# Fourth attention of a transformer block kernel: mask added to the scores by TensorE, maxima and subtraction from PSUM, another order of work on TensorE and ScalarE

**Profiler page.** One profiled execution on the slowest core, in us unless ns is written; L12 is line 12 of the kernel. 1 busy time (PEld: TensorE's weight loads), 2 busy tenths in 40 slices (PEclk: granted clock), 3 DMA queues, 4 the chain that ended last, 5 costly groups with the idle time before them and its releaser, 6 DMA issues. The chain is left out here.

```text
span 1207.9 us, 21125 instructions
## 1 busy us (share of the span) xinstructions
PE 1059.1 (88%) x6964; PEld 768.2 (64%) x6967; DVE 906.4 (75%) x1700; ACT 777.5 (64%) x1242; POOL 542.1 (45%) x728
## 2 busy tenths in 40 slices
PE   4889956599899978999889999999867698999998
PEld 2544524344577856555668888888656476888886
DVE  4667988623787767798787777777788877777777
ACT  5567868389656744777437777777475355777774
POOL 8242637002526613126525666666201156666662
PEclk8788977799999998999989999999997699999999
DMA  5763130378224315541223344333110001344441
GB/s 185 223 190 104 47 88 1 93 190 213 94 59 126 113 35 160 155 138 51 62 79 114 122 153 160 122 122 113 42 18 2 27 13 56 120 123 120 118 125 68
DMA packets 73711, 124.97 MB, mean 103 GB/s; under 512 B 10224, under 2 KB 43440, under 8 KB 72998
## 3 DMA queue, kind: packets, MB, share of 16 engines
q1 hardware_dynamic: 71910, 117.60, 33.2%
q0 software_dynamic: 864, 6.03, 1.5%
q10 hardware_dynamic: 864, 0.39, 0.1%
HBM read 107.95 MB, written 15.45 MB: 102 GB/s over the span
## 5 line engine op out<-in xcount | busy, mean ns | idle before, releaser
L2128 POOL TENSOR_TENSOR f_up_lo<-f_w_up,f_up_hi 128x1024 fp32r<-128x1024 f32 (+1 forms) x70 | 164.7, 2352 | 164.1 <-ACT f_up_hi L1978 164.1
L1136 ACT ACTIVATE a_probs<-a_p_sc 128x1024 f32<-128x1024 f32 x192 | 189.3, 1019 | 27.2 <-PE a_p_sc L1008 19.6
L1280 DVE TENSOR_REDUCE a_maxes<-a_p_max 128x2 f32<-128x512 f32 x256 | 160.0, 680 | 49.5 <-PE a_p_max L975 49.1
L1008 PE MATMUL a_p_sc<-a_q,a_k 75*128 75x256 bf16 (+1 forms) x768 | 118.7, 282 | 12.9 <-DMA a_q<-a_neg_t 8.1
L1813 PE MATMUL f_p_y<-f_hid_hi,f_down_hi 128*128 128x512 f32 x304 | 121.0, 398 | 4.0 <-DVE f_hid_lo L2280 1.9
L1813 PE MATMUL f_p_y<-f_hid_lo,f_down_hi 128*128 128x512 f32 x304 | 119.9, 394 | 0.0
L1813 PE MATMUL f_p_y<-f_hid_hi,f_down_lo 128*128 128x512 f32 x304 | 119.4, 393 | 0.0
L1029 PE MATMUL a_p_out<-a_probs,all_v 128*32 128x256 f32 x1536 | 111.5, 402 | 0.0
L1008 PEld LDWEIGHTS a_p_sc<-a_q,a_k 75*128 75x128 bf16 (+1 forms) x768 | 68.8, 100 | 61.2 <-ACT a_probs L1136 21.5
L2245 DVE TENSOR_TENSOR f_p_u<-f_p_u,p_x_t 128x512 f32<-128x512 f32 x67 | 46.9, 699 | 78.9 <-PE f_p_u L1799 78.8
L975 PE MATMUL a_p_max<-a_k,a_q 72*128 72x256 bf16 x512 | 90.8, 290 | 13.2 <-DMA a_q<-q_parts 8.1
(11 more groups left out here) (427 smaller groups left out, 2750.3 us busy)
## 6 DMA issues: line engine op xcount, KB each, us to landing
f_coef<-coef SPq DMA_DIRECT2D x43, 512.0 KB, 3.7
f_w_up<-in_w SPq DMA_DIRECT2D x70, 256.0 KB, 3.0
a_q<-q_parts SPq DMA_DIRECT2D x48, 288.0 KB
f_w_down<-in_w SPq DMA_DIRECT2D x76, 128.0 KB, 2.1
a_k<-k_plain SPq DMA_DIRECT2D x96, 96.0 KB
a_k<-k_unit SPq DMA_DIRECT2D x24, 192.0 KB
outs<-p_out SPq DMA_DIRECT2D x32, 128.0 KB, 2.0
p_whole<-outs SPq DMA_DIRECT2D x32, 128.0 KB, 2.6
```

The source lines that it names most:

```text
L1008: last = nc.tensor.matmul(p_sc[pair % 2][:, h % 2, t * D:(t + 1) * D], k_of(b, h, K_ROWS)[:, t * P:(t + 1) * P], q_of(b, h, K_ROWS), start ...
L1136: nc.scalar.activation(probs[b % 2][:, 2 * pair:2 * pair + 2, :, :].rearrange("p h t d -> p h (t d)"), p_sc[pair % 2][:], ACT.Exp, scale=s ...
L1280: nc.vector.tensor_reduce(maxes[b % 3][:, :, h], p_max[:, n % 3, :].rearrange("p (t d) -> p t d", t=NK), axis=AX.X, op=ALU.max, negate=Tru ...
L2128: nc.gpsimd.tensor_tensor(up_lo[slot(t, 2)][:, 0:width], w_up[slot(t, 2)][:, 0:width], up_hi[slot(t, 2)][:, 0:width], ALU.subtract).then_i ...
```

**Timings so far.**

| | us |
|---|---|
| median of 3 runs | 1210.97 (1207.23 to 1227.05) |
| the profiled execution | 1209.67 |
| its span | 1207.9 |
| VectorE busy in the span | 906.4 (75%) |
| TensorE busy in the span | 1059.1 (88%) |
| ScalarE busy in the span | 777.5 (64%) |
| scores of the fourth attention, first and last start on TensorE | 882.9 and 939.1 |
| last instruction that adds this attention to x, start | 960.2 |

**Reference program.**

```python
def _L3_xattn_ref(x, cond, mask, wq, bq, wk, bk, wv, bv, wo, bo):
    ...
    inv_sqrt_d = np.float32(1.0 / np.sqrt(D))
    q = _w8a8_linear(x, wq, bq).reshape(B, N, H, D).transpose(0, 2, 1, 3)
    k = (cond @ wk.T + bk).reshape(B, L, H, D).transpose(0, 2, 1, 3)
    v = (cond @ wv.T + bv).reshape(B, L, H, D).transpose(0, 2, 1, 3)
    scores = jnp.einsum('bhnd,bhld->bhnl', q, k) * inv_sqrt_d + mask[:, None]
    attn = jax.nn.softmax(scores, axis=-1)
    o = jnp.einsum('bhnl,bhld->bhnd', attn, v)
    o = o.transpose(0, 2, 1, 3).reshape(B, N, C)
    return _w8a8_linear(o, wo, bo)
```

**Change tried.** The mask is split into a rounded part and a rest, both in the type float32r. For each tile and each of the two banks, TensorE first writes the product of the identity with the rounded part (start of the accumulation), adds the scores, and then adds the product of the identity with the rest: four products of 128 x 512 more for each tile. The factor of the scores goes into the scale and the bias of the queries. VectorE takes the maxima of each bank from PSUM and subtracts them on the way from PSUM to SBUF; the instructions that scaled and masked are gone. The banks of `p_s` are now free for the next tile only after the subtraction. The split is prepared once: two copies on ScalarE and one subtraction on GpSimd. In the loop, TensorE weighs, turns the queries and turns the output before the scores, and multiplies the output last; ScalarE copies the turned probabilities before it rounds the output.

```diff
--- before.py
+++ after.py
@@ -2999,6 +2999,9 @@
         bias_o = st.sb("bias_o", [P, D])
         bias_v = st.sb("bias_v", [P, D])
         mask = st.sb("mask", [P, NI, L])
+        mask_hi = st.sb("mask_hi", [P, NI, L], F32R)
+        mask_lo = st.sb("mask_lo", [P, NI, L], F32R)
+        ident_whole = st.sb("ident_whole", [P, P], F32R)
         own = st.sb("own", [P, 4])
         bk = st.sb("bk", [P, NK])
         bq = st.sb("bq", [P, NK])
@@ -3040,6 +3043,9 @@
         chain = st.sem("chain")
         own_loaded = st.sem("own_loaded")
         b_loaded = st.sem("b_loaded")
+        mask_loaded = st.sem("mask_loaded")
+        mask_rounded = st.sem("mask_rounded")
+        mask_split = st.sem("mask_split")
         scale_stored = st.sem("scale_stored")
         scale_loaded = st.sem("scale_loaded")
         bk_ready = st.sem("bk_ready")
@@ -3063,7 +3069,6 @@
         q_turned = st.sem("q_turned")
         q_copied = st.sem("q_copied")
         s_done = st.sem("s_done")
-        masked = st.sem("masked")
         topped = st.sem("topped")
         shifted = st.sem("shifted")
         exped = st.sem("exped")
@@ -3089,8 +3094,8 @@
             def _(sp):
                 for t, name in ((bk, "xk_b"), (own, "own")):
                     sp.dma_start(t[:], a[name]).then_inc(own_loaded, 16)
-                for t, name in ((bq, "xq_b"), (mask, "mask")):
-                    sp.dma_start(t[:], a[name]).then_inc(b_loaded, 16)
+                sp.dma_start(mask[:], a["mask"]).then_inc(mask_loaded, 16)
+                sp.dma_start(bq[:], a["xq_b"]).then_inc(b_loaded, 16)
                 for t, name in ((bias_v, "xv_b"), (bias_o, "xo_b")):
                     src = a[name]
                     sp.dma_start(t[:], bass.AP(src.tensor, src.offset, [[0, P], [1, D]])).then_inc(b_loaded, 16)
@@ -3113,7 +3118,10 @@
 
                 for odd in range(2):
                     nc.gpsimd.memset(v_pairs[64 * odd:64 * odd + 64, :, :, 2 * XC + odd], 1.0).then_inc(zeroed, 1)
-                pool.wait_ge(b_loaded, 4 * 16)
+                pool.wait_ge(zeroed, 3)
+                pool.wait_ge(mask_rounded, 2)
+                nc.gpsimd.tensor_tensor(mask_lo[:], mask[:], mask_hi[:], ALU.subtract).then_inc(mask_split, 1)
+                pool.wait_ge(b_loaded, 3 * 16)
                 pool.wait_ge(norm.xn_ready, BY_VECTOR)
                 pool.wait_ge(norm.xn_by_act, NI - BY_VECTOR)
                 for i in range(NI):
@@ -3185,12 +3193,20 @@
                                                    m.ident[:])
                     last.then_inc(q_turned, 1)
 
+                def add_mask(r, part, i):
+                    return nc.tensor.matmul(p_s[r][:], ident_whole[:], bc(part[:, i, :], [0, 8], [1, L]),
+                                            start=part is mask_hi, stop=part is mask_lo)
+
                 def scores(i):
                     pe.wait_ge(q_copied, i + 1)
                     pe.wait_ge(k_copied, 2 if i < NI // 2 else 4)
                     pe.wait_ge(k_by_vector, 2 if i < NI // 2 else 4)
-                    if i >= 1:
-                        pe.wait_ge(masked, 2 * i)
+                    if i == 0:
+                        pe.wait_ge(mask_split, 1)
+                    for r in range(2):
+                        if i >= 1:
+                            pe.wait_ge(shifted, 2 * i - 1 + r)
+                        add_mask(r, mask_hi, i)
                     for k in range(NK):
                         for j in range(2):
                             for r in range(2):
@@ -3200,8 +3216,9 @@
                                         p_s[r][64 * b2:64 * b2 + 64, (2 * k + j) * P:(2 * k + j + 1) * P],
                                         q_t[i % 2][rows, k, j, 64 * b2:64 * b2 + 64],
                                         k_pairs[rows, k, 2 * i + b2, :, :].rearrange("p h l -> p (h l)"),
-                                        start=True, stop=True)
-                    last.then_inc(s_done, 1)
+                                        start=False, stop=False)
+                    for r in range(2):
+                        add_mask(r, mask_lo, i).then_inc(s_done, 1)
 
                 def turn_probs(i):
                     pe.wait_ge(exped, i + 1)
@@ -3278,22 +3295,23 @@
                     if i + 3 < NI:
                         turn_x(i + 3)
                         queries(i + 3)
+                    if i < NI:
+                        weigh(i)
+                    if i + 3 < NI:
+                        turn_q(i + 3)
+                    if i >= 2:
+                        turn_o(i - 2)
                     if i + 2 < NI:
                         scores(i + 2)
-                    if i < NI:
-                        weigh(i)
+                    if i + 1 < NI:
+                        turn_probs(i + 1)
                     if i < 2:
                         two_values(4 + 2 * i)
                         two_values(5 + 2 * i)
                     if i == 0:
                         turn_weights(1)
-                    if i + 3 < NI:
-                        turn_q(i + 3)
                     if i >= 2:
-                        turn_o(i - 2)
                         outputs(i - 2)
-                    if i + 1 < NI:
-                        turn_probs(i + 1)
 
             @block.scalar
             def _(act):
@@ -3337,7 +3355,7 @@
                     if i == 0:
                         act.wait_ge(own_ready, 2)
                     if i >= 2:
-                        act.wait_ge(s_done, i - 1)
+                        act.wait_ge(s_done, 2 * i - 2)
                     for k in range(NK):
                         for j in range(2):
                             last = copy(q_t[i % 2][:, k, j, :], p_q[:, D + k * P:D + (k + 1) * P], ACT.Identity,
@@ -3345,7 +3363,7 @@
                     last.then_inc(q_copied, 1)
 
                 def exps(i):
-                    act.wait_ge(shifted, i + 1)
+                    act.wait_ge(shifted, 2 * i + 2)
                     copy(s[i % 2][:], s[i % 2][:], ACT.Exp).then_inc(exped, 1)
 
                 def copy_probs(i):
@@ -3368,11 +3386,14 @@
                          ACT.Copy).then_inc(o_turned_copied, 1)
 
                 norm.table(act, m.ident)
+                copy(ident_whole[:], m.ident[:], ACT.Copy).then_inc(mask_rounded, 1)
                 norm.scalar(act)
                 act.wait_ge(own_loaded, 2 * 16)
                 act.wait_ge(bk_ready, 1)
                 copy_keys(0)
                 whole_weights(0)
+                act.wait_ge(mask_loaded, 16)
+                copy(mask_hi[:], mask[:], ACT.Copy).then_inc(mask_rounded, 1)
                 act.wait_ge(norm.shift_ready, 1)
                 for i in range(BY_VECTOR, NI):
                     norm.apply_by_act(i)
@@ -3401,18 +3422,18 @@
                         scale_q(i + 3)
                     if i + 1 < NI:
                         exps(i + 1)
-                    if i == 0:
-                        copy_weights(1)
                     if i >= 2:
                         copy_o(i - 2)
                     if i + 3 < NI:
                         copy_q(i + 3)
                     if i + 4 < NI:
                         whole_x(i + 4)
+                    if i + 1 < NI:
+                        copy_probs(i + 1)
+                    if i == 0:
+                        copy_weights(1)
                     if 1 <= i <= NI:
                         whole_o(i - 1)
-                    if i + 1 < NI:
-                        copy_probs(i + 1)
                     if i in (3, 4):
                         front.split_high(act, lambda out, src: copy(out, src, ACT.Copy), i - 3)
 
@@ -3458,21 +3479,17 @@
 
                 def soften(i):
                     n = i % 2
-                    dve.wait_ge(s_done, i + 1)
                     if i >= 2:
                         dve.wait_ge(p_turned, 2 * (i - 1))
-                    m_i = mask[:, i, :]
-                    m_b = bass.AP(m_i.tensor, m_i.offset, [list(m_i.ap[0]), [0, 8], [1, L]])
                     for r in range(2):
-                        v.scalar_tensor_tensor(s[n][:, 8 * r:8 * r + 8, :],
-                                               p_s[r][:].rearrange("p (h l) -> p h l", h=8), XC ** -0.5,
-                                               m_b, ALU.mult, ALU.add).then_inc(masked, 1)
-                    dve.wait_ge(masked, 2 * i + 2)
-                    v.tensor_reduce(top[n][:], s[n][:], axis=AX.X, op=ALU.max).then_inc(topped, 1)
-                    dve.wait_ge(topped, i + 1)
-                    t = top[n][:]
-                    v.tensor_tensor(s[n][:], s[n][:], bass.AP(t.tensor, t.offset, [list(t.ap[0]), [1, XH], [0, L]]),
-                                    ALU.subtract).then_inc(shifted, 1)
+                        dve.wait_ge(s_done, 2 * i + r + 1)
+                        v.tensor_reduce(top[n][:, 8 * r:8 * r + 8], p_s[r][:].rearrange("p (h l) -> p h l", h=8),
+                                        axis=AX.X, op=ALU.max).then_inc(topped, 1)
```

(15 more changed lines are left out.)

**After the run.** Run time stayed within half a per cent, down by 0.40%.

The changed kernel took 1207.48 us (median of 20 runs, 1201.28 to 1214.54) against 1212.11 us before (20 runs, 1207.23 to 1227.05). The ratio is 0.9960, with a 95% interval of 0.9943 to 0.9976: 4.8 us less, between 2.9 and 6.9. The same kernel measured again, on another occasion, gave 0.9972 (0.9946 to 0.9999).

A forecast was written before the change was run, and what follows sets the result against it. VectorE was the bound, with TensorE becoming it at 7.4 us or more in a tile. A period of 7.7 us, 0.8 less, over about 7 tiles gave 6 us: 1205 us, between 1198 and 1213 us.

The forecast's parts named there:

- VectorE is the bound, busy for 40.06 of 45 us: In the changed stage, VectorE limits the time: busy 40.06 of 45 us, against 34.28 for TensorE.
- 1.2 us less for VectorE in a tile: Scaling and masking removed save 1.31 us, PSUM reads cost about 0.1 back; VectorE needs 6.4 us in a tile.
- The weighing ahead of the scores ends VectorE's wait of 0.7 us in a tile: In each tile, weighing moved before the scores should end VectorE's wait of about 0.7 us for TensorE.
- Four products for the mask, 0.23 us each and 0.9 us in a tile: TensorE's added products of 512 columns: 0.23 us each, 0.9 us in a tile, up to 1.8 at half clock.
- TensorE, with 7.4 us of work in a tile, becomes the bound: TensorE's 6.5 us in a tile plus the products make 7.4 us or more, giving only part of the gain back.
- The scores of a tile are finished long before VectorE comes to them: TensorE's scores are ready long before VectorE needs them, although their banks are held longer; no size given.
- A period of 7.7 us over about 7 tiles, 0.8 less: A tile of the stage falls from 8.54 to 7.7 us; over about 7 tiles this is 6 us.
- The preparation of the mask lies beside other work: Preparing the mask overlaps other work; no cost was put in the sum for it.
- The way to the slower side: TensorE's clock stays low, products cost 1.8 us, waits for ScalarE stay: tile 9.5 us, kernel 1218 us; slower: chance 0.02.
- TensorE's clock: TensorE's mean clock was 0.77 where the change acts; no rise was forecast.

**Why the prediction was right in its time, and where a step missed.**

The prediction said 1205 us, 6 us less, and the kernel took 1207.48, 4.6 less by the medians and 4.8 by the ratio. The main cause of the gain is the new order on TensorE and ScalarE, in which the weighing stands ahead of the scores: put into the kernel before by itself, it took 0.9968 of the time of before (0.9943 to 0.9993), and the whole change 0.9960. Moving the mask with the old order kept made the kernel slower, 1.0091 (1.0061 to 1.0121). Beside the new order the move is neutral as far as the measurement goes. Against the order alone, VectorE was busy for 8.3 us less in the stage of the fourth attention, but waited 10.3 and 6.6 us more for TensorE in the two profiles of the changed kernel.

- **VectorE is the bound, busy for 40.06 of 45 us: right.** With the order changed and the mask neither on VectorE nor on TensorE, the kernel took 0.9921 of the time before (0.9890 to 0.9952), and the stage was 11 us shorter. Work off VectorE seems to count, if nothing is put on TensorE for it, though the interval still touches that of the order alone.
- **1.2 us less for VectorE in a tile: right.** Over the 8 tiles of the stage its busy time fell by 10.0 us, from 81.7 to 71.7; 0.7 us of that is less lengthening of its instructions beside GpSimd, which leaves 9.3 us, 1.2 in a tile. The halves read from PSUM take 1.29 and 1.28 us where whole tiles from SBUF took 1.22 and 1.23. The Trainium skill, "VectorE: DVE Perf Modes", "The perf-mode tier table", has reductions and operations of two tensors in fp32 at the single rate from SBUF and from PSUM alike; these rows agree, as only about 0.06 us for each pair comes on top.
- **The weighing ahead of the scores ends VectorE's wait of 0.7 us in a tile: right.** The wait for the weighing fell from 5.3 to 1.5 us over the stage, with the order alone and in the first profile of the whole change (2.0 in the second). The prediction counted it as one term beside the mask's relief. But the order alone took 3.9 us off the kernel, as much as the 4.8 and 3.4 us of the whole change within the intervals. Of the 3.6 us that the stage became shorter with the order alone, 2.0 are less waiting of all kinds, and 1.8 come from fewer collisions with GpSimd, which the prediction did not have.
- **Four products for the mask, 0.23 us each and 0.9 us in a tile: too small.** They took 1.22 us at full clock and 1.84 us in a tile at a lower clock. The 0.23 us came from a long unbroken stream of products of that size; here they come in pairs between products of other shapes, and a pair took 0.65 or 0.57 us. That the change of shape makes the difference is likely, but no run shows it.
- **TensorE, with 7.4 us of work in a tile, becomes the bound: the direction right, the sum wrong in two terms that partly cancel.** The products were dearer, but the rest of TensorE's work became shorter at the higher clock, which the sum did not have. So TensorE was busy for only 4.4 and 2.4 us more over the 8 tiles (64.4 before, 68.8 and 66.8 after), 0.3 to 0.6 us in a tile instead of 0.9. It was not busy all the time either, and in part waited for ScalarE.
- **"The scores of a tile are finished long before VectorE comes to them": wrong.** This is the step that failed outright. VectorE waited 11.5 us in one profile and 7.9 us in the other before its maxima, in 6 of 8 tiles, against 1.0 us for the scores before. Without the products 4.5 us of this wait are left, so the step fails even without them, and they add 7.0 and 3.4 us. With products of the same size put ahead of the turning of the probabilities, the wait was 4.7 us, but the kernel was no faster (0.9965), since VectorE's other waits grew and it collided more with GpSimd. So the hold of the score banks is not the whole cost. Whether it is TensorE's whole work or the new place of the products stays open.
- **A period of 7.7 us over about 7 tiles, 0.8 less: near as a mean, from too long a start.** From the first to the eighth tile's maxima it was 57.9 us before, and 55.8 and 52.8 us in the two profiles after: 8.0 and 7.5 us for each tile. The mean before was 8.3 and not the 8.54 us of the one tile that the prediction took, so a tile became 0.3 and 0.7 us shorter. The shortest periods were 6.2 us; the first four, up to the fifth tile's maxima, took 7.2 to 9.9 us. TensorE also computes values there: those of the last tiles are not computed ahead of the loop, but in its first two turns.
- **The preparation of the mask lies beside other work: right.** The first maxima began 17.2 us after the start of the stage instead of 15.5. Without the products, but with the mask still split, it was 15.7, and with the order alone, which has neither, 16.1. So no cost of the split shows, and the first tile's own products cost about 1 to 1.5 us.
- **The way to the slower side**, 9.5 us in a tile at a clock that stays low, did not happen with the new order. The slower side did come with the old order: there the weighing stood behind 3.5 us of scores and products, VectorE waited 20.8 us for it over the stage, and the kernel took 1220.18 us.
- **TensorE's clock, which the sum left at its old mean, rose.** The mean over the stage rose from 0.79 to 0.87 and 0.90. A low clock did cost where it came: in the seventh tile of the changed kernel VectorE waited 1.73 us for the products at a clock of 0.56 in one profile, and 0.19 us at full clock in the other. The Trainium skill, "TensorE: Matmul & The Clock Gate", "Part 1: The HAM clock gate", says that the idle state is the slow one and activity releases the throttle; these two traces agree in direction, as TensorE's busy share of the stage rose from 70% (64.4 of 91.6 us) to 77% (68.8 of 89.4 us). The other runs are less clear: 72% with a clock of 0.81 for the order alone, 73% with 0.87 for the change without its products. The order alone does not give the rise. In all profiles with the masking off VectorE the clock was 0.85 to 0.91, in the old order too, and in the two with the masking on it 0.79 and 0.81; these are single profiles.

That the total came out right was in part luck. The sum started from a period that was 0.3 us too long, counted the products too low and no wait for the scores, and left out the rise of the clock and the collisions with GpSimd, and these errors partly cancelled. What stays open is whether the mask's move adds anything beside the new order: 0.9960 and 0.9972 against 0.9968 are the same within intervals of about 0.2 to 0.3% to either side.

**What to carry to other kernels.**

When work goes from the engine that is the bound to the one next to it, look at where the new work lands in that engine's order, and at who waits for what stands behind it: the same move of work made the kernel 0.9% slower with the consumer's input behind the new work, and changed nothing measurable with it ahead. Try the reordering by itself before moving work. If it gives all of the gain, the move can be left out.

Price short groups of products from groups of the same kind, not from the spacing in a long stream, and count the receiving engine's total in a tile as well as their place: where products of the same size stood in another place, the time was the same within the intervals.

**What the runs showed of the hardware.**

A VectorE instruction can take much longer while GpSimd works. The addition to x (128x256) usually takes 0.43 us; this one, from the changed kernel, took 1.22 us while GpSimd subtracted:

```profile
932.05 1.22 DVE L3524 TENSOR_TENSOR all_x<-all_x,c_y 128x256 f32<-128x256 f32 x1
```

```profile
931.72 1.27 POOL L604 TENSOR_TENSOR p_first_lo<-p_first_raw,p_first_hi 128x512 fp32r<-128x512 f32 x1 [3.94 <-ACT p_first_hi L3438]
```

GpSimd's row is the second one. The addition, which would have ended at about 932.5, ended at 933.27, just after GpSimd's 932.99. The Trainium skill, "SBUF — State Buffer", "SBUF: two separate sides", says that the two engines share one pair of ports, which is locked for a whole instruction; the rows agree, with 0.8 us lost here. The 16 subtractions from PSUM kept within 678 and 681 ns in this run, but none of them ran at the same time as a GpSimd instruction, so they show nothing of this.

It is not only additions of two tensors. Scaling the output (128x256, one large input in SBUF) usually takes 0.35 us; in the kernel before it took 0.87 us beside an addition on GpSimd that started at the same time:

```profile
924.22 0.87 DVE L2549 TENSOR_SCALAR c_o<-c_o,c_o_factor 128x256 f32<-128x256 f32 x1
```

```profile
924.22 0.72 POOL L3121 TENSOR_TENSOR all_x<-all_x,c_bias_o 128x256 f32<-128x256 f32 x1 [7.54 <-ACT c_s L3349]
```

Over the stage such collisions cost VectorE between 1.4 and 3.2 us, depending on where each engine stood in its loop. That is as much as several of the differences between the kernels compared.

The stage of one and the same kernel differed by 3.5 us between two profiles (88.9 and 85.4), more than the difference between several of the kernels compared. Of this, 3.0 us lie in two periods. From the first tile's maxima to the second's it was 8.7 against 7.2 us, and from the sixth's to the seventh's 8.4 against 6.9 us. In both places the longer profile shows a low TensorE clock (0.59 from 892 to 896 us, 0.56 from 933.6 to 937.5) and the other one full clock. The ratios of repeated runs, not one trace, carry the verdicts.
